# A routed feed-forward stage whose slot rows are added into the output by accumulating scatters, in place of planes of results and a mixing stage

### What is the reference?

```python
def _L0_ffn_ref(x, gate_W, gate_b, expert_W, expert_b):
    E, K = 8, 2
    EPS, W_THRES, TEMP = (0.0001, 0.1, 1.0)
    scores = jnp.maximum((x @ gate_W + gate_b) / TEMP, EPS)
    p = jax.nn.softmax(scores, axis=-1)
    _, topk_idx = jax.lax.top_k(p, K)
    topk_mask = jax.nn.one_hot(topk_idx, E, dtype=p.dtype).sum(-2) > 0
    w = jnp.maximum(p, W_THRES)
    w_gather = jnp.take_along_axis(w, topk_idx, axis=-1)
    total = jax.lax.stop_gradient(w_gather.sum(-1, keepdims=True))
    w = w / total
    comb = jnp.where(topk_mask, w, jnp.zeros_like(w))
    y = jnp.einsum('bsd,edf->bsef', x, expert_W) + expert_b
    return jnp.einsum('bsef,bse->bsf', y, comb) / K
x = x + _L0_gnn_ref(_layernorm(x), adj, ...)
x = x + _L0_ffn_ref(_layernorm(x)[None], ...)[0]
```

### Which lines change?

The output tensor takes `x2` early, chunk by chunk, by plain stores. Each row of `xn2_d` becomes 520 wide: behind the 512 features stand its eight final mixing weights, computed on GpSimd and ScalarE in two halves of the nodes; a blank row 0 serves for missing rows. A slot's gather brings the weights along. ScalarE copies the expert's column into `w_row`, scales the slot's result by it, and GpSimd adds the rows into the output with an accumulating indirect DMA. `yn_d`, both planes, the loads back and the mixing on VectorE go. An expert's slots have distinct nodes, but slots of different experts can name the same node: the first slot of an expert, and every slot that isn't full, is issued only after all slots before it have landed (`landed`, counted by SyncE). VectorE computes for which slot that is, and to which row missing rows are sent (one row that the expert does not use otherwise in this slot, 36 or so instructions of which most stand between the first three slots). Two of VectorE's three late low parts of the expert weights (`ew_lo`) go to GpSimd, ahead of its gathers. The scatters run two slots behind, where they ran one behind.

```diff
-DVE_EARLY = (0, 1, 2)
+POOL_LATE = (EARLY, EARLY + 1)
-        xn2_d = nc.dram_tensor("xn2_d", (N, F), F32).ap()
-        yn_d = nc.dram_tensor("yn_d", (TOPK * N + NS * P, F), F32).ap()
+        FW = F + E
+        xn2_d = nc.dram_tensor("xn2_d", (N + 1, FW), F32).ap()
+        xn2_tiles = xn2_d[1:N + 1, :].rearrange("(t p) f -> p t f", p=P)
...
+            def weights(pool, i):
+                here = slice(i * HALF, (i + 1) * HALF)
+                mine, top, total = pw[:, here, :], tops[:, i, :], sums_w[:]
...
+                pool.wait_ge(choice_s, CHOICE * 2 * (i + 1))
+                pool.wait_ge(top_s, i + 1)
+                step(pool.tensor_tensor(mine, scores[:, here, :], wide(top), ALU.subtract))
+                pool.wait_ge(wexp_s, i + 1)
+                over_experts(total, mine, ALU.add)
+                step(pool.tensor_tensor(total, total, minus_w[:], ALU.pow))
+                step(pool.tensor_tensor(mine, mine, wide(total), ALU.mult))
+                step(pool.tensor_scalar(mine, mine, W_THRES, 1.0, ALU.max, ALU.mult))
+                step(pool.tensor_tensor(mine, mine, sel[:, here, :], ALU.mult))
+                over_experts(total, mine, ALU.add)
+                step(pool.tensor_scalar(total, total, float(TOPK), 1.0, ALU.mult, ALU.mult))
+                step(pool.tensor_tensor(total, total, minus_w[:], ALU.pow))
+                step(pool.tensor_tensor(mine, mine, wide(total), ALU.mult))
+            def weights_out(sp, i):
+                here = slice(i * HALF, (i + 1) * HALF)
+                sp.wait_ge(w_s, WSTEPS * (i + 1))
+                sp.dma_start(xn2_tiles[:, here, F:FW], pw[:, here, :]).then_inc(w_out, 16)
...
                     for c in range(NC):
+                        here = slice(c * TC, (c + 1) * TC)
+                        sp.wait_ge(x2_s, (c + 1) * TC)
+                        sp.dma_start(out_tiles[:, here, :], x2[:, here, :]).then_inc(x2_out, 16)
                         sp.wait_ge(xn2_s, (c + 1) * TC)
-                        sp.dma_start(xn2_d.rearrange("(t p) f -> p t f", p=P)[:, c * TC:(c + 1) * TC, :], spare(c)).then_inc(xn2_out, 16)
+                        sp.dma_start(xn2_tiles[:, here, 0:F], spare(c)).then_inc(xn2_out, 16)
+                    weights_out(sp, 0)
...
-                    pool.wait_ge(xn2_s, NC * TC)
+                    weights(pool, 0)
                     early_lo(4)
...
                 def _(sp):
-                    by_tile = yn_d[0:TOPK * N, :].rearrange("(a t p) f -> a p t f", a=TOPK, p=P)
-                    ...
-                    for i in range(NT // G0):
-                        sp.dma_start(back0[:, i * G0:(i + 1) * G0, :], by_tile[0][:, i * G0:(i + 1) * G0, :]).then_inc(back0_in[i], 16)
-                    ...
-                    for i in range(NT // G1):
-                        sp.dma_start(back1[:, i * G1:(i + 1) * G1, :], by_tile[1][:, i * G1:(i + 1) * G1, :]).then_inc(back1_in[i], 16)
-                    for t in range(NT):
-                        sp.wait_ge(mixed, NT + t + 1)
-                        sp.dma_start(out_tiles[:, t, :], x2[:, t, :]).then_inc(out_s, 16)
+                    weights_out(sp, 1)
+                    sp.sem_inc(landed, 1)
+                    def body(s, k, r, last):
+                        sp.wait_ge(y_out[r], k * 16 + 16)
+                        sp.sem_inc(landed, 1)
+                    slot_tiles(sp, body)
...
-                    def scatter(s):
-                        pool.wait_ge(y_s, s + 1 + XR)
-                        pool.indirect_dma_start(yn_d, bass.IndirectOffsetOnAxis(ap=to[:, s:s + 1], axis=0),
-                                                y_ring[:, s % XR, :], None).then_inc(y_out[s % XR], 16)
+                    def add_rows(s):
+                        pool.wait_ge(z_s, s + 1)
+                        begun = pool.value_load(first_s[0:1, s:s + 1], min_val=1, max_val=NS)
+                        pool.wait_ge(landed, begun)
+                        pool.sem_inc(carried, 1)
+                        pool.indirect_dma_start(out, bass.IndirectOffsetOnAxis(ap=to[:, s:s + 1], axis=0),
+                                                y_ring[:, s % XR, :], None, compute_op=ALU.add).then_inc(y_out[s % XR], 16)
+                    weights(pool, 1)
+                    for e in POOL_LATE:
+                        pool.wait_ge(ewhi_s, e - EARLY + 1)
+                        pool.tensor_tensor(ew_lo[:, e], ew_raw[:, e], ew_hi[:, e].bitcast(F32), ALU.subtract).then_inc(ewlo_p_s, 1)
...
                     for s in range(NS):
                         if s + XR < NS:
                             gather(s + XR)
-                        if s:
-                            scatter(s - 1)
-                    scatter(NS - 1)
+                        if s == 2:
+                            pool.wait_ge(sc_step, AT_TO)
+                        if s >= 2:
+                            add_rows(s - 2)
+                    add_rows(NS - 2)
+                    add_rows(NS - 1)
...
+                    def weigh(j, r):
+                        act.wait_ge(wr_s, j + 1)
+                        act.wait_ge(y_s, j + 1 + XR)
+                        act.activation(y_ring[:, r, :], y_ring[:, r, :], ACT.Identity, scale=w_row[:, r:r + 1]).then_inc(z_s, 1)
                     def body(s, k, r, last):
                         act.wait_ge(turned3, s + 1)
                         act.activation(xt_hi[:, r, :], p_t[:, r, :], ACT.Copy).then_inc(xthi_s, 1)
+                        e = act.value_load(slot_e[0:1, bass.ds(s, 1)], min_val=0, max_val=E - 1)
+                        ...
+                        act.activation(w_row[:, r:r + 1], xg[:, r, F:FW][:, bass.ds(e, 1)], ACT.Copy).then_inc(wr_s, 1)
+                        if not isinstance(s, int) or s >= 2:
+                            weigh(s - 2, (r + 1) % XR)
...
                 (vector, after the bias add of a slot)
+                        if isinstance(s, int) and s == 0:
+                            unchosen()
+                        elif isinstance(s, int) and s == 1:
+                            order()
+                        elif isinstance(s, int) and s == 2:
+                            targets()
...
-                    (20 steps: softmax, weights of the two planes, slots in use)
-                    for t in range(NT):
-                        dve.wait_ge(back0_in[t // G0], 16)
-                        dve.scalar_tensor_tensor(x2[:, t, :], back0[:, t, :], wts[:, 0, t:t + 1], x2[:, t, :], ALU.mult, ALU.add).then_inc(mixed, 1)
-                    for t in range(NT):
-                        dve.wait_ge(back1_in[t // G1], 16)
-                        dve.wait_ge(mixed, t + 1)
-                        dve.scalar_tensor_tensor(x2[:, t, :], back1[:, t, :], wts[:, 1, t:t + 1], x2[:, t, :], ALU.mult, ALU.add).then_inc(mixed, 1)
```

More of the change, by code:

```diff
@@ L68 @@
 EARLY = 5
-DVE_EARLY = (0, 1, 2)
+POOL_LATE = (EARLY, EARLY + 1)
 def layer_kernel(nc, x, adj_t, w, a_in, w1, b1, w2, b2, w3, b3, w4, b4,
-                 gate_w, gate_b, expert_w, expert_b, ident, head_pick, before, route, prefix, out):
+                 gate_w, gate_b, expert_w, expert_b, ident, head_pick, before, route, prefix, blank, out):
     with ExitStack() as whole:
@@ L211, in layer_kernel @@
             eps2 = sb(lay, "eps2", [P, 2 * TC])[:, 0:TC]
-            pad(lay, H * P * 2 + NT * H * 2 * 4 - P * 2 - 2 * NT * E * 4 - 2 * P * 2 - E * 4 - E * E * 4 - TC * 32 - 3 * TC * 8)
+            pw = sb(lay, "pw", [P, NT, E])
+            tops = sb(lay, "tops", [P, 2, NT // 2])
+            minus_w = sb(lay, "minus_w", [P, NT // 2])
+            sums_w = sb(lay, "sums_w", [P, NT // 2])
+            quad = sb(lay, "quad", [P, NT // 2, E // 2])
             x2 = sb(lay, "x2", [P, NT, F])
@@ L689, in choose, with top_score, step, over_experts @@
                 yield dve.tensor_scalar(sel[:, tiles], sel[:, tiles], float(TOPK), None, ALU.is_lt)
+            WSTEPS, W_SUB = 14, 1
+            HALF = NT // 2
+            def top_score(dve, i):
+                dve.tensor_reduce(tops[:, i, :], scores[:, i * HALF:(i + 1) * HALF, :], AX.X, ALU.max).then_inc(top_s, 1)
+            def weights(pool, i):
+                here = slice(i * HALF, (i + 1) * HALF)
+                mine, top, total = pw[:, here, :], tops[:, i, :], sums_w[:]
+                wide = lambda a: a.unsqueeze(2).broadcast_to([P, HALF, E])
+                done = [WSTEPS * i]
+                def step(ins):
+                    done[0] += 1
+                    ins.then_inc(w_s, 1)
+                    pool.wait_ge(w_s, done[0])
+                def over_experts(dst, src, op):
+                    step(pool.tensor_tensor(quad[:], src[:, :, 0:4], src[:, :, 4:8], op))
+                    step(pool.tensor_tensor(quad[:, :, 0:2], quad[:, :, 0:2], quad[:, :, 2:4], op))
+                    step(pool.tensor_tensor(dst, quad[:, :, 0], quad[:, :, 1], op))
+                pool.wait_ge(choice_s, CHOICE * 2 * (i + 1))
+                pool.wait_ge(top_s, i + 1)
```

(136 more changed lines are left out.)

47 lines of the change are left out of this document (15 added, 32 removed).

### What does the profiler show before the change?

How to read it: one execution, slowest core, us unless ns; L and a number is a source line. 1 busy time by engine, 2 the same in 40 slices (tenths; PEclk the granted TensorE clock), 3 DMA queues, 4 the chain that set the end, 5 groups by cost and what they waited for, 6 DMA issues and landing times. The chain is left out here.

```text
span 764.2 us, 14783 instructions
## 1 busy us (share of the span) xinstructions
PE 677.5 (89%) x5681; PEld 592.6 (78%) x5682; DVE 591.4 (77%) x959; ACT 461.1 (60%) x758; POOL 217.9 (29%) x197
## 2 busy tenths in 40 slices
PE   2999957999999999999999999799974599999940
PEld 2667726999999999999999999577751388888830
DVE  5568896988889999999989998778878944444466
ACT  4654879988888898889889993545544011111100
POOL 1700000222123123223321332133331356666520
PEclk9899987999999999999999999799996599999985
DMA  8121003101101110111020004951014234445599
GB/s 304 69 83 55 1 0 98 57 30 56 57 30 57 56 57 30 57 57 38 20 67 1 2 2 166 343 213 54 20 49 159 69 124 161 165 161 162 161 377 351
DMA packets 37019, 76.75 MB, mean 100 GB/s; under 512 B 4128, under 2 KB 5408, under 8 KB 36960
## 3 DMA queue, kind: packets, MB, share of 16 engines
q1 hardware_dynamic: 30720, 55.47, 20.8%
q0 software_dynamic: 6240, 20.45, 8.2%
HBM read 57.30 MB, written 18.61 MB: 99 GB/s over the span
## 5 line engine op out<-in xcount | busy, mean ns | idle before, releaser
L829 ACT ACTIVATE sg<-p_s,d_bias 128x512 fp8e4<-128x512 f32 x512 | 299.4, 761 | 39.7 <-PE p_s L1086 39.7
L1199 PE MATMUL p_acc<-uv,sg 128*128 128x195 bf16 x2048 | 257.2, 248 | 2.9 <-DVE sg L885 2.8
L1205 PE MATMUL p_acc<-uv,m 128*128 128x195 bf16 x2048 | 257.2, 248 | 0.0
L1199 PEld LDWEIGHTS p_acc<-uv,sg 128*128 128x128 fp8e4 x2048 | 180.5, 98 | 7.9 <-DVE sg L885 3.7
L1205 PEld LDWEIGHTS p_acc<-uv,m 128*128 128x128 fp8e4 x2048 | 179.9, 97 | 0.3 <-DVE m L890 0.3
L743 POOL TENSOR_TENSOR sums<-sums,scale 128x520 f32<-128x520 f32 x32 | 45.1, 1409 | 335.6 <-DVE sums L901 335.6
L885 DVE SCALAR_TENSOR_TENSOR sg<-sg,adj 128x512 uint32<-128x512 uint32 x128 | 113.6, 888 | 7.6 <-ACT sg L829 7.5
L890 DVE TENSOR_TENSOR m<-sg,adj 128x512 uint32<-128x512 uint32 x128 | 103.2, 807 | 4.4
L1371 ACT ACTIVATE xt_hi<-p_t 128x512 fp32r<-128x512 f32 x39 | 23.3, 598 | 118.7 <-PE p_t L1518 118.7
L901 DVE TENSOR_REDUCE sums<-p_acc 128x130 f32<-128x390 f32 x128 | 69.1, 560 | 23.0 <-PE p_acc L1205 17.4
L1459 DVE TENSOR_TENSOR ring<-p_y,eb_bc 128x512 f32<-128x512 f32 x39 | 27.0, 691 | 73.6 <-issue 47.6
(11 more groups left out here) (245 smaller groups left out, 955.8 us busy)
## 6 DMA issues: line engine op xcount, KB each, us to landing
adj_in<-in_adj_t SPq DMA_DIRECT2D x32, 512.0 KB, 3.6
ew_raw<-in_expert_w SPq DMA_DIRECT2D x8, 1024.0 KB, 14.1
x<-in_x SPq DMA_DIRECT2D x4, 1024.0 KB, 7.8
xn_d<-num SPq DMA_DIRECT2D x4, 1024.0 KB, 4.8
back<-yn_d SPq DMA_DIRECT2D x4, 1024.0 KB, 11.9
back<-yn_d SPq DMA_DIRECT2D x8, 512.0 KB, 9.7
out_x<-x SPq DMA_DIRECT2D x16, 256.0 KB, 4.8
xs<-in_x SPq DMA_DIRECT2D x3, 1024.0 KB, 11.5
```

What stands on the lines that cost most here:

```text
L829: act.activation(sg[:, half % RH, g % GH, j, :], p_s[:, n % 2, :], ACT.Sign, bias=d_bias[:, t, h:h + 1], saturate=False).then_inc(sign_don ...
L1199: pe.matmul(p_acc[:, i, DXX // 2:DXX], sg[:, ring, g, j, here], uv[:, first + j, h, 1].rearrange("p k d -> p (k d)"), start=(first + j == ...
L1205: mm = pe.matmul(p_acc[:, i, 0:DXX // 2], m1[:, ring, g, j, here], uv[:, first + j, h, 0].rearrange("p k d -> p (k d)"), start=False, stop ...
```

### How fast was the old version?

| | us |
|---|---|
| profiled execution, device time | 765.98 |
| its span in the profile | 764.2 |
| TensorE's last matmul of the slots starts | 734.34 |
| first mixing instruction (line 1490) starts | 736.10 |
| last group of stores to the output is issued | 747.47 to 760.25 |
| TensorE busy in 640 to 660 (all slots in full run) | 20.00 of 20 |
| DMA share in the same stretch, and in 740 to 752 | 0.49, 1.05 |
| GpSimd busy in the same stretch (640 to 660) | 11.79 of 20 |

### What was predicted before the run?

TensorE was taken to pace the slots at 3.21 us each, VectorE and the queues the end behind them; 765.7 - 21 (end) + 5 (slots' lag) + 4 (order waits) = about 753 us, range 744 to 768.

### Faster or slower?

The kernel now needs 6.1% more time.

The changed kernel takes 812.04 us (median of 4 runs, 811.08 to 813.98) where the kernel before takes 765.5 us (median of 4 runs of the same comparison, 764.65 to 766.13). The ratio is 1.0613, with a 95% interval of 1.0594 to 1.0632: 46.5 us slower.

A forecast was written before the change was run, and what follows sets the result against it.

The forecast's parts named there:

- The mixing stage and the stores behind the slots go, and 21 us with them: Behind the last slot: only an accumulating scatter's landing is left, so the end comes at about 743, 21 us earlier.
- Three buffers hide most of the order waits in the loop, and the waits at the end cost 4 us: In the slots: rings hide most order waits; several such slots in a row at the end add 4 us.
- the chain (an issue and a landing): At each expert's first and partly filled slot: issue of 1 us plus landing of 4 us, against 3.21 us a slot.
- An accumulating transfer takes about 4 us to land: At the adds into the output: landing put at about 4 us, against 2.7 us for a plain scatter.
- The slots lag by 5 us, with the first gathers some 4 us later: Head and first slots: new GpSimd and VectorE work delays them; lag 5 us, net of the 20 removed steps.
- A slower kernel comes through a landing of about 7 us, with about 18 slots waiting, at 790 us: In the slots: about 18 of 39 wait some 8 us each, about 790 us; slower in any way had chance 0.19.

### Why was the prediction wrong?

The main cause of the loss is that 17 of the 39 adds wait until the add before them has landed, in a queue that has no slack to make the delay good. An ordered accumulating add comes 5.76 us after the one before it, an unordered one 3.20 us; from the first add to the last this makes 165.1 us where TensorE's pace of 3.21 us a slot would need 122. With the waits taken away alone, by giving each expert rows of its own in a scratch tensor, the kernel took 767.99 us in place of 812.04, against 765.5 before: 44.1 of the 46.5 us lost. That was a single run, but the four runs of the changed kernel lie within 2.9 us. The other two terms nearly cancel: the first add goes out 23.4 us later than the first scatter did, and behind the last one 19.5 us are saved.

Point by point:

- *The mixing stage and the stores behind the slots go, and 21 us with them.* The mechanism is right, and nearly the size: with plain transfers and no order, the time from the last matmul to the end fell from 29.47 to 10.20 us, by 19.3. In the changed kernel itself it fell only to 23.08, since the last four adds stand in a row there, issued at 786.58, 792.82, 798.35 and 803.94 us, the last three each behind the landing of the one before. From the last issue to the end the gain is there in full: 8.3 us in place of 27.7.
- *Three buffers hide most of the order waits in the loop, and the waits at the end cost 4 us.* This is the step that failed: put at 4 us, the waits cost 44. The count (about 18 waits against 17) and the chain (an issue and a landing) were near: 1 + 4 us were put against 3.21, and 5.76 were measured. But buffers hide a single delay, not a mean rate. With 17 intervals of 5 us and 21 of 3.21, the mean is already 4.0 us, above TensorE's 3.21; by this working more buffers would not have moved the last add, though no run tried them. In the prediction's own terms the waits come to some 30 us (17 × 5 + 21 × 3.21, less 122), and the sum to about 780 us in place of 753. An unordered add would have to be much faster than a slot to win the delay back. It isn't: GpSimd issues an accumulating add in 1.59 us, not the 1.0 us put there, and with the slot's gather (0.99) and two gaps of 0.30 this is 3.18 us. So every wait's 2.56 us (5.76 - 3.20) stayed in the sum, 43.5 us for the 17, partly in the slots and partly behind the last of them.
- *An accumulating transfer takes about 4 us to land.* It took 4.9 (plain: 2.7 to 2.9). Mis-sized by 0.9 us, which the 17 waits make into some 15 by estimate. With plain scatters and the order kept the kernel took 768.64 us: an ordered interval was 3.55 us, an unordered one mostly 2.57 to 2.6, and from the first scatter to the last it took 121.3 us, as in the kernel before.
- *The slots lag by 5 us, with the first gathers some 4 us later.* This term was mis-sized too, and would have broken the forecast by itself: with the order waits taken away alone, the last add was still issued 21.5 us later than the last scatter before (757.91 against 736.46), and 767.99 us were measured where the sum without its 4 us for the waits gives about 750. The routing block starts 3.8 us later, its first gather goes out 12.4 us later (610.75 against 598.36), and the first matmul with expert weights starts 9.3 us later. The prediction counted GpSimd's new work in the order of its own queue and left out that it stops VectorE: two VectorE instructions took 4.65 us in place of 0.30 while GpSimd cut the low parts, and a third 4.29 us in place of 0.18 before the block. With the two late low parts put back on VectorE alone, the slowest instruction of the kind that had taken 4.65 us took 0.35 and the kernel 808.05 us in place of 812.04, so moving them cost some 4.0 us, under a tenth of the loss. More of the lag lies behind the first matmul. VectorE computes the adds' target rows between the first three slots and has them at 637.08 us, where it had the scatters' at 600.03, before the first slot. So the first add goes out 21.1 us after that first matmul, where the first scatter went out after 7.0. The prediction names this work and gives it no price of its own. A queue whose own work fills 3.18 of 3.21 us a slot can't win the delay back; with plain scatters and no order, where it needs 2.57, it won back part, and the kernel took 761.43 us. What computing the target rows earlier would give was not tried.
- *A slower kernel comes through a landing of about 7 us, with about 18 slots waiting, at 790 us.* The mechanism was named, with too high a threshold and too low a price: 4.9 us sufficed for 812 us. 18 waits of 8 us against a pace of 3.21 are 86 us in the prediction's own terms, where 37 lead from 753 to 790; the rest was taken to be hidden, and in the runs hardly anything was.

Whether a version without the order would be worth having was not tried in a form that computes the whole output. The run without order waits gives an estimate: with accumulating adds into separate rows, a form whose output lacks the experts' part, the kernel took 767.99 us in a single run, and the kernel before 766.22 beside it. Without other changes the late first add would use up what the end gains.

### What carries over to other kernels?

When transfers depend on one another through memory, divide the time from the first to the last by their number, ordered and unordered intervals together, and hold this mean against the pace of the engine that sets the time; by the working above, buffers help only where the mean is below it. Price the issue of the unordered transfers as well, since they must make up what the ordered ones lose. Look also at when the first transfer can go out, for a queue without slack carries a late start to its end. And an engine that is given new work off the critical path has to be looked at for what it stops, not only for when it ends.

### What did the runs show of the hardware?

- An accumulating indirect transfer of 128 rows of 2 KB takes 1.59 us of GpSimd to issue where the plain one takes 0.99, and 4.9 to 5.0 us to land where the plain one takes 2.7 to 2.9, whether its rows are shared or its own. In the software queue the kernel with plain scatters has 6240 packets (39 gathers and 39 scatters, 80 each on the mean) and the accumulating one 8736, so 64 more for each scatter, while the bytes counted are the same (20.61 MB). Gathers issued among such adds land in 4.3 to 4.4 us in place of 3.3 to 3.4. The Trainium skill, Collectives: The Full Stack, section "The bandwidth ceiling: the fold count and why AG ≠ RS ≠ AR", says of the adding transfers of collectives that each chunk gets two read descriptors where a copy gets one; the added packets here point the same way, but no run shows the descriptors.
- A GpSimd instruction can stop VectorE for about its whole length. A VectorE instruction on 128x128 float16 in SBUF took up to 4.65 us in place of 0.30, twice, about as long as one GpSimd subtraction of 128x2048 (8.95 us for two), and when these subtractions were moved away no instruction of its kind took over 0.35 us. The other direction doesn't show here: GpSimd's subtractions took 4.5 to 4.9 us in both kernels. VectorE's work on PSUM was not stopped: before, four subtractions with one operand in PSUM took 2.48 us together from 573.61 on, while GpSimd's subtraction ran from 571.74 to 576.31. The Trainium skill, SBUF — State Buffer, section "SBUF: two separate sides", says that the two engines share a pair of ports under an exclusive lock that is held for a whole instruction, and that only some kinds of VectorE instructions take it; the trace agrees, with 4.65 us in place of 0.30 for a VectorE instruction that was stopped.
